# A pair of first-stage jobs changes places with two network jobs in a spectral mixing kernel

**Profile.** One profiled execution on the slowest core, in us unless ns is written; L12 is line 12 of the kernel. 1 busy time (PEld: TensorE's weight loads), 2 busy tenths in 40 slices (PEclk: granted clock), 3 DMA queues, 4 the chain that ended last, 5 costly groups with the idle time before them and its releaser, 6 DMA issues.

```text
span 485.4 us, 9811 instructions; the slowest of 8 cores (480.9 to 485.4 us)
## 1 busy us (share of the span) xinstructions
PE 448.0 (92%) x3992; PEld 365.7 (75%) x3992; DVE 292.4 (60%) x594; ACT 191.2 (39%) x368; POOL 93.2 (19%) x93
## 2 busy tenths in 40 slices
PE   2569999899998999989996889999999999999996
PEld 2569888578785887758763568888888888888885
DVE  0222356743567445684588487777777777777762
ACT  1122567735677456774696222221222122112210
POOL 2000000100001000000020154334433443344330
PEclk9997999999999999999999999999999999999999
DMA  7999148895455945867214479777777776765113
GB/s 205 325 342 322 57 146 256 291 290 197 150 214 198 337 184 168 274 259 259 59 49 174 101 232 286 270 241 245 251 261 258 235 255 219 241 218 221 72 59 130
DMA packets 49563, 103.76 MB, mean 214 GB/s; under 512 B 3056, under 2 KB 35824, under 8 KB 41584
## 3 DMA queue, kind: packets, MB, share of 16 engines
q1 hardware_dynamic: 49072, 102.08, 62.8%
q0 software_dynamic: 448, 1.06, 0.9%
HBM read 69.58 MB, written 33.55 MB: 212 GB/s over the span
## 4 chain that ended last, share of the span: by engine, by line
PE 77%; DVE 9%; DMA 6%; ACT 3%; issue 3%; POOL 1%; SPq 1%; DVEq 0%; POOLq 0%
PE ps L379 12%; PE ps L381 12%; PE ps L380 12%; PE ps L429 10%; PE ps L404 10%; PE ps L415 6%; PE ps L417 6%; PE ps L373 6%; DMA xbuf<-xw 6%; PE ps L463 3%; DVE E_lo L616 2%; ACT shrunk L533 2%; DVE modes L606 2%; PE ps L437 1%; DVE V L631 1%
## 5 line engine op out<-in xcount | busy, mean ns | idle before, releaser
L379 PE MATMUL ps<-u_hi,fuse_hi 128*128 128x512 f32 x256 | 101.0, 395 | 2.9 <-POOL u_lo L698 1.9
L380 PE MATMUL ps<-u_lo,fuse_hi 128*128 128x512 f32 x256 | 100.8, 394 | 0.0
L381 PE MATMUL ps<-u_hi,fuse_lo 128*128 128x512 f32 x256 | 100.7, 394 | 0.0
L404 PE MATMUL ps<-cst,xbuf 128*64 128x66 f32 x2048 | 73.3, 234 | 20.0 <-DMA xbuf<-xw 15.9
L404 PEld LDWEIGHTS ps<-cst,xbuf 128*64 128x64 f32 x2048 | 68.5, 147 | 28.0 <-issue 21.8
L698 POOL TENSOR_TENSOR u_lo<-fuse_raw,u_hi 128x512 fp32r<-128x512 f32 x32 | 41.7, 1305 | 108.6 <-ACT u_hi L498 96.0
L379 PEld LDWEIGHTS ps<-u_hi,fuse_hi 128*128 128x128 f32 x256 | 48.2, 188 | 12.1 <-issue 2.5
L381 PEld LDWEIGHTS ps<-u_hi,fuse_lo 128*128 128x128 f32 x256 | 48.2, 188 | 10.8
L380 PEld LDWEIGHTS ps<-u_lo,fuse_hi 128*128 128x128 f32 x256 | 48.2, 188 | 8.4
L498 ACT ACTIVATE u_hi<-modes 128x512 fp32r<-128x512 f32 x32 | 20.2, 632 | 87.0 <-DVE modes L593 87.0
L698 POOL TENSOR_TENSOR u_lo<-modes,u_hi 128x512 fp32r<-128x512 f32 x32 | 41.2, 1288 | 67.3 <-ACT u_hi L498 52.6
(11 more groups left out here) (49 smaller groups left out, 519.8 us busy)
## 6 DMA issues: line engine op xcount, KB each, us to landing
xbuf<-xw SPq DMA_DIRECT2D x31, 1024.0 KB, 8.5
et<-spill SPq DMA_DIRECT2D x64, 256.0 KB, 5.2
xbuf<-xp SPq DMA_DIRECT2D x16, 1024.0 KB, 9.1
out<-ot_even SPq DMA_DIRECT2D x8, 1024.0 KB, 6.9
spill<-E_hi SPq DMA_DIRECT2D x14, 512.0 KB, 4.5
spill<-E_lo SPq DMA_DIRECT2D x14, 512.0 KB, 4.7
out<-modes SPq DMA_DIRECT2D x7, 1024.0 KB, 7.0
xbuf<-xw SPq DMA_DIRECT2D x2, 512.0 KB, 8.0
```

What stands on the lines that cost most here:

```text
L379: mm(mix_out(o), w_hi, u_hi[m % 2][:, k, :], start=(k == 0), stop=False)
L380: mm(mix_out(o), w_hi, u_lo[m % 2][:, k, :], start=False, stop=False)
L381: return mm(mix_out(o), w_lo, u_hi[m % 2][:, k, :], start=False, stop=(k == CB - 1))
L404: last = mm(bank(n, i // 4)[h0:h0 + H // 2, (i % 4) * SN:(i % 4 + 1) * SN], xc[:, q % XB, c0 + i, h0:h0 + H // 2], f_w, start=True, stop=True)
```

**Timings so far.**

| What | Value |
|---|---|
| Median of three runs | 503.42 us (486.19 to 524.29) |
| The profiled execution's own time | 487.14 us |
| Its span, slowest core (core 6) | 485.4 us |
| TensorE (PE) busy | 448.0 us, 92% |
| VectorE (DVE) busy | 292.4 us, 60% |
| ScalarE (ACT) busy | 191.2 us, 39% |
| Chain that ended last, by engine | PE 77%, DVE 9%, DMA 6%, ACT 3%, issue 3% |

**Task.**

```python
Z = rfft2(x, norm='ortho')                     # x: (4, 512, 128, 128) float32
# on the 64 x 33 lowest modes, per group of 64 channels (8 groups), complex:
h = gelu(Z @ w1 + b1)                          # real and imaginary part apart
y = softshrink(h @ w2 + b2, 0.01)
Z[:64, :33] = y                                # the other modes stay
y = irfft2(Z, s=(128, 128), norm='ortho')
out = x + einsum('oc,bchw->bohw', fuse_w, y)
```

**Patch.** In the first three blocks the seventh of the eight pairs of `s1` jobs of the next block (the sixth that stands between network jobs) leaves its place ahead of `l2` 4 and goes behind `l2` 5. Before, the order there is `l1` 5, `t` 0, `t` 1, `s1`, `s1`, `l2` 4, `l2` 5, `i1` 0, `i1` 1, `t` 2; after, it is `l1` 5, `t` 0, `t` 1, `l2` 4, `l2` 5, `s1`, `s1`, `i1` 0, `i1` 1, `t` 2. The slots follow from the order of the list, and so do the copies on ScalarE and VectorE. The last block has no such pair.

```diff
-S1_PAIR_BEFORE = (("s2", 0), ("l1", 1), ("l1", 2), ("l1", 3), ("l1", 4), ("l1", 5), ("l2", 4))
+S1_PAIR_BEFORE = (("s2", 0), ("l1", 1), ("l1", 2), ("l1", 3), ("l1", 4), ("l1", 5))
...
         if cb < last:
+            jobs += some_s1(2)
             jobs += [("i1", 0, cb), ("i1", 1, cb), ("t", 2, cb), ("t", 3, cb), ("t", 4, cb)]
             jobs += some_s1(S1_JOBS) + [("i1", 2, cb)] + (last_rows_back(cb) if cb < last - 1 else [])
```

**Forecast.** Past the input stage TensorE was taken to set the pace, with short idles for VectorE or ScalarE. V copies 0.9 us earlier, 2.4 to 2.7 us over three blocks, off 487.14 us gave 484.5 us, range 481 to 504 us.

**Outcome.** Faster: a run takes 0.56% less time than it did.

| What | Before | After |
|---|---|---|
| Ratio of times, after to before | | 0.9944 (0.9926 to 0.9962) |
| Profiled execution's own time | 487.14 us | 483.18 us |
| Its span, slowest core | 485.4 us (core 6) | 481.4 us (core 2) |
| Period: first transpose of block 0 to that of block 1, same cores | 59.88 us | 59.02 us |

The kernel is 0.56% faster, 2.7 us of 487. The ratio leaves disturbed executions of both kernels out; the plain medians of the eleven runs taken for the comparison, 501.85 us before and 485.70 us after, do not, and their distance says nothing of the change.

What follows compares the result with a forecast made beforehand.

Steps and rivals of the forecast that it cites:

- TensorE idles 1.1 us ahead of transpose 2 four times: Join of two blocks: transpose 2 waits 1.1 us for the last network job's subtraction, four times, three in changed blocks.
- the relus start 2.0 us earlier: ScalarE at the block's end: with the pair behind them, both relu groups can start at 84.42, not 86.46.
- the last subtraction ends near 90.0 us: VectorE, behind the relus of the network jobs: the last subtraction ends near 90.0, not 91.97.
- more than half of this is lost again: Block's end: second E_lo waits for E_hi, ends at 93.3, not 94.24; V copies start at 93.4, 0.9 us earlier.
- transpose 2 starts 1.0 us earlier: TensorE at the join: transpose 2 starts at the unchanged end of both inverse jobs, 91.04, 1.0 us earlier.
- the way to slower: Pair's slots go to transposes 2 and 3; copies a microsecond later cost about 0.8 us per block, giving 489 us.
- no input load comes late: Input chunk released by the pair: requested 2 us later but read four pairs on, so no load is late.
- The time, 484.5 us: Whole kernel: 484.5 us forecast against the profiled execution's 487.14 us, half a per cent less.
- The gain of 2.4 to 2.7 us: Three changed blocks: V copies 0.9 us earlier in each, together 2.4 to 2.7 us; the last block keeps its order.
- The range's upper end, 504 us: Whole kernel: upper end of 481 to 504 us, set by the same kernel's earlier spread of 486.19 to 524.29 us.

**Why the prediction was right in its mechanism and where it missed.**

The main cause: in three of the four blocks, two network jobs no longer stand behind a pair of first-stage jobs. Their relus on ScalarE start 2.0 us sooner, VectorE's subtractions end 2.0 us sooner, and VectorE comes to its copies of the transposed modes (V) 0.87 us sooner (12.47 us after the block's first transpose, before 13.34). The period from one block's first transpose to the next block's fell from 59.88 to 59.02 us; over the three blocks six of the eight cores took 2.6 us less (166.45 to 166.49 us, before 169.08 to 169.11), and the kernel takes 0.9944 (0.9926 to 0.9962) of its time before. That the early subtractions are the cause is shown by a run in the old order with nothing moved, in which network jobs 4 and 5 lost two of four relus and one of two subtractions: period 59.01 us, and ratio 0.9945 (0.9926 to 0.9965). That the new places do not do it is shown by the changed kernel with its relus held back by 0.85 us: period 59.52 us, and in the run with 1.58 us 60.26 us.

- **That TensorE idles 1.1 us ahead of transpose 2 four times.** Misread, without harm: it is 1.08 us three times and 0.30 us in the last block, which keeps its order and its 0.3 us.
- **That the relus start 2.0 us earlier, and the last subtraction ends near 90.0 us on the clock of the trace before.** Right: 2.02 us earlier, and 9.03 us after the first transpose, which is 89.96 on that clock.
- **That more than half of this is lost again, because the second inverse job keeps its end, and ScalarE's copy of its result (E_hi) and VectorE's remainder (E_lo) follow.** Right. The second E_lo was put at 93.3 us on the old clock, 12.4 us after the first transpose; it ended at 91.54, or 12.43 us. VectorE idled 0.25 us ahead of it until E_hi was there. In the run with fewer relus the subtractions ended 0.39 us sooner still, and the V copies started no sooner (12.46 us).
- **That transpose 2 starts 1.0 us earlier.** A little small: 11.19 to 9.95 us, 1.24 us. It started 0.17 us before the profile lets the inverse jobs end (89.06 against 85.53 + 3.70 = 89.23). Only 0.87 us of it passed on, and 0.41 us stands as a new wait of TensorE for the second E_lo, ahead of the next first-stage job. Delaying the changed kernel's relus by 1.58 us showed that the V copies and not transpose 2 count: transpose 2 then started at 11.18 us, as before the change, and the period was 60.26 us, 0.38 us longer than before.
- **That the way to slower is the pair's slots and copies: a microsecond late, and each block loses about 0.8 us.** The mechanism exists and was not reached, and its size was too large. With the relus 0.85 and 1.58 us late transpose 2 waited 0.33 and 0.38 us for VectorE's copy of the pair. At 0.85 us the period was still 0.36 us shorter than before; at 1.58 us it was 0.38 us longer, and the kernel 0.29% slower (0.10% to 0.47%).
- **That no input load comes late.** TensorE waited for no load between 40 and 260 us in the trace after the change. The 0.5 us that core 2 lost in one `s1` job there has no cause named in the profile. Such pauses occur with no job moved as well: the run with fewer relus has them (0.6 us on core 2, 1.9 us on core 1). Their cause stays open.
- **The time, 484.5 us.** Here the step that failed is the base of the sum. The gain of 2.4 to 2.7 us was taken from 487.14 us, the time of the one profiled execution, as the forecast says; but the kernel's median stood at 503.42 us, and against that median 484.5 us is a fall of 3.8%, seven times what the terms give. The terms themselves were sized right: 2.6 of 487.1 us is 0.54%, and the change brought 0.56%, 2.7 us. So the time 484.5 us holds only beside executions like the profiled one (487.14 us before, 483.18 us after), and it is no forecast for the median. A ratio would have said it. The range's upper end, 504 us, was drawn from the spread of the kernel's own executions; that the median after, 485.70 us, lies inside the range tests nothing about the change.

With the relus held back by 1.58 us, TensorE had finished the pair at 86.50, but VectorE stayed idle until 87.01, when the first relus were ready, and came to the pair's copies (0.77 us) only behind the subtractions, at 90.65, 4 us after the pair's end. Transpose 2 and both E_lo waited behind these copies. The Trainium skill, in "PSUM — Partial Sum Buffer", section "Engine vs sequencer instructions", says that the queues of ScalarE and VectorE are strictly first in, first out; this trace agrees. "Perfetto Trace Analysis", section "Optimization Strategy", of the Trainium skill advises to find an engine's gaps and make what they depend on start sooner. Here the gap of 1.1 us ahead of transpose 2 went, and 0.87 us per block was won: the length of a gap is not yet the gain, because the next wait in line can take part of it back.

What stays open: between 40 and 260 us the changed kernel's third inverse jobs still wait 2.1 us in all for the copies of V, and no kernel was run that shortens those waits.

**What to carry to other kernels.**

When a queue order is rearranged so that a slow chain starts sooner, follow the chain to the last wait that both orders share, and take the difference there: of 2.0 us won at the relus 0.87 us was left at the copies of V. Work that is moved out of the way on one engine is moved on the others that walk the same list as well; the pair's 0.77 us of copies now stand behind the subtractions on VectorE, harmless while the chain is early, but with the relus 1.58 us late they made the block 0.38 us longer than before. Compare blocks by a period inside the trace when the gain is near half a per cent: the first was the same to 0.02 us on eight cores, where the spans of those cores differ by 2.5 us (478.9 to 481.4). Look at more than one period and core: in the second, two of the eight cores were 0.2 and 0.5 us above the other six.

**What the runs showed of the hardware that was not expected.**

The idle copies, put in to delay ScalarE by 0.5 us each, were shorter than the relus of the same shape, and delayed it by 0.4 us each. From the trace of the kernel with four of them, core 1, duration in ns as least, median and most:

```profile
L535 ACT ACTIVATE shrunk<-ps x12: 460/470/487, 83.5 to 205.1; 128x352 f32<-128x352 f32 x12
...
L539 ACT ACTIVATE shrunk<-ps,shrink_b x96: 547/557/602, 59.3 to 257.4; 128x352 f32<-128x352 f32 x96
```

Both read 352 columns of PSUM; the relu (L539) takes its bias from a tile, the copy (L535) has none, and it is 87 ns shorter. Four copies in a row took 1.54 us, less than four times 470 ns, so neighbours overlap, by (4 x 0.47 - 1.54) / 3 = 0.11 us at each of the three joints. The functions differ as well as the bias, and the runs here don't part the two. The Trainium skill, "ScalarE: Activation LUTs", section "What ACT_TABLE_LOAD costs", gives 93 ns for a bias operand with one value per partition, and the same 93 ns for the overlap of neighbours. The difference of 87 ns agrees with the first within 6 ns, if all of it is the bias; the overlap measured here, about 113 ns, is larger than the second.
